# A vision block's tail: final layer norm in one pass or in two groups of tiles

## The edit

It touches the tail alone. Each of the two buffers is loaded by two transfers with a semaphore each (tiles 0 to 3, then 4 to 6). GpSimd waits for a group's two pieces before it adds that group's tiles. VectorE aggregates group 0 after the statistics of tile 3, and forms its reciprocal and offset after those of tile 4. ScalarE takes the root of variance plus epsilon with epsilon as the activation's bias, and normalises tiles 0 to 3, then takes the root of group 1, and normalises tile 4; VectorE normalises tiles 5 and 6. One store goes out per group.

```diff
-NY_DVE = 4
+GROUPS = (slice(0, 4), slice(4, NY))
@@ SyncE
             for k, (to, rows) in enumerate(((y, y_even), (y_2, y_odd))):
                 sp.wait_ge(y_add[k], 16 * (E // 2 - 1))
-                sp.dma_start(to[:, :, :], rows.rearrange("(p t) d -> p t d", t=NY)).then_inc(y_in[k], 16)
+                for g, part in enumerate(GROUPS):
+                    sp.dma_start(to[:, part, :], rows.rearrange("(p t) d -> p t d", t=NY)[:, part, :]).then_inc(y_in[k][g], 16)
             out_rows = out.rearrange("(p t) d -> p t d", t=NY)
-            for part, done in ((slice(0, NY_DVE), y_norm), (slice(NY_DVE, NY), y_norm_act)):
-                sp.wait_ge(done, part.stop - part.start)
-                sp.dma_start(out_rows[:, part, :], y_n[:, part, :]).then_inc(y_out, 16)
+            sp.wait_ge(y_norm_act, GROUPS[0].stop)
+            sp.dma_start(out_rows[:, GROUPS[0], :], y_n[:, GROUPS[0], :]).then_inc(y_out, 16)
+            sp.wait_ge(y_norm, NY - GROUPS[1].start - 1)
+            sp.wait_ge(y_norm_act, GROUPS[0].stop + 1)
+            sp.dma_start(out_rows[:, GROUPS[1], :], y_n[:, GROUPS[1], :]).then_inc(y_out, 16)
@@ ScalarE
-            act.wait_ge(y_var, 1)
-            act.activation(std2[:, 1, :], std2[:, 0, :], ACT.Sqrt).then_inc(y_std, 1)
+            def root_y(g):
+                act.wait_ge(y_var, g + 1)
+                act.activation(std2[:, 0, GROUPS[g]], mv2[:, GROUPS[g], 1], ACT.Sqrt, bias=cst[0:YT, C_EPS:C_EPS + 1])\
+                    .then_inc(y_std, 1)
+            def normalise_y(t):
+                act.activation(y_n[:, t, :], y[:, t, :], ACT.Identity, bias=std2[:, 2, t:t + 1],
+                               scale=std2[:, 1, t:t + 1]).then_inc(y_norm_act, 1)
+            root_y(0)
             act.wait_ge(y_rstd, 1)
-            for t in range(NY_DVE, NY):
-                act.activation(...)
+            for t in range(GROUPS[0].stop):
+                normalise_y(t)
+            root_y(1)
+            act.wait_ge(y_rstd, 2)
+            normalise_y(GROUPS[1].start)
@@ GpSimd
-            pool.wait_ge(y_in[0], 16)
-            pool.wait_ge(y_in[1], 16)
-            for t in range(NY):
-                pool.tensor_tensor(y[:, t, :], y[:, t, :], y_2[:, t, :], ALU.add).then_inc(y_pair, 1)
+            for g, part in enumerate(GROUPS):
+                pool.wait_ge(y_in[0][g], 16)
+                pool.wait_ge(y_in[1][g], 16)
+                for t in range(part.start, part.stop):
+                    pool.tensor_tensor(y[:, t, :], y[:, t, :], y_2[:, t, :], ALU.add).then_inc(y_pair, 1)
@@ VectorE (add_y and count_y hold the adds and bn_stats of before)
+            def aggregate_y(g):
+                for t in range(GROUPS[g].start, GROUPS[g].stop):
+                    last = dve.bn_aggr(mv2[:, t, :], bn2[:, t, :])
+                last.then_inc(y_var, 1)
+            def scale_y(g):
+                part = GROUPS[g]
+                dve.wait_ge(y_std, g + 1)
+                link(dve.reciprocal(std2[:, 1, part], std2[:, 0, part]))
+                dve.scalar_tensor_tensor(std2[:, 2, part], mv2[:, part, 0], -1.0, std2[:, 1, part], ALU.mult, ALU.mult)\
+                    .then_inc(y_rstd, 1)
+            add_y(0)
+            for t in range(1, NY):
+                add_y(t)
+                last = count_y(t - 1)
+                if t == GROUPS[0].stop:
+                    link(last)
+                    aggregate_y(0)
+                if t == GROUPS[0].stop + 1:
+                    scale_y(0)
+            link(count_y(NY - 1))
+            aggregate_y(1)
+            scale_y(1)
+            for t in range(GROUPS[1].start + 1, NY):
+                dve.tensor_scalar(y_n[:, t, :], ...).then_inc(y_norm, 1)
```

More of the change, by code:

```diff
@@ L191, in build @@
         mv2 = sb("mv2", [YT, NY, 2])
-        std2 = sb("std2", [YT, 4, NY])
+        std2 = sb("std2", [YT, 3, NY])
         y_n = sb("y_n", [YT, NY, D])
@@ L236, in build @@
         y_add = [sem(n) for n in ("y_add_even", "y_add_odd")]
-        y_in = [sem(n) for n in ("y_in_even", "y_in_odd")]
+        y_in = [[sem(f"y_in_{n}{g}") for g in range(2)] for n in ("even", "odd")]
         x_psum, xT_ready, gu_done, gu_rest, silu_ready, h_ready, down_done, out_ready = (sem(n) for n in (
@@ L1030, in _ @@
             act.copy(o_hi[:, :], o_exp[:, (E - 2) % OUTS, :]).then_inc(o_hi_ready, 1)
-            act.wait_ge(y_var, 1)
-            act.activation(std2[:, 1, :], std2[:, 0, :], ACT.Sqrt).then_inc(y_std, 1)
-            act.wait_ge(y_rstd, 1)
-            for t in range(NY_DVE, NY):
-                act.activation(y_n[:, t, :], y[:, t, :], ACT.Identity, bias=std2[:, 3, t:t + 1],
-                               scale=std2[:, 2, t:t + 1]).then_inc(y_norm_act, 1)
+            def root_y(g):
[6 more added lines that the diff above has]
+            root_y(0)
+            act.wait_ge(y_rstd, 1)
+            for t in range(GROUPS[0].stop):
[3 more added lines that the diff above has]
+            normalise_y(GROUPS[1].start)
         @block.gpsimd
@@ L1470, in _ @@
             weigh(E - 1)
[L1472 to L1490, removed]
+            def add_y(t):
+                dve.wait_ge(y_pair, t + 1)
+                dve.wait_ge(last_psum, t + 1)
+                dve.tensor_tensor(y[:, t, :], y[:, t, :], bank[Y_BANKS[t]][0:YT, 0:D], ALU.add).then_inc(y_sum, 1)
@@ new lines, in count_y @@
+            def count_y(t):
+                dve.wait_ge(y_sum, t + 1)
+                return dve.bn_stats(bn2[:, t, :], y[:, t, :])
+            def aggregate_y(g):
[8 more added lines that the diff above has]
+                    .then_inc(y_rstd, 1)
@@ new lines, in _ @@
+            add_y(0)
[11 more added lines that the diff above has]
+            for t in range(GROUPS[1].start + 1, NY):
+                dve.tensor_scalar(y_n[:, t, :], y[:, t, :], mv2[:, t, 0:1], std2[:, 1, t:t + 1],
```

## What the kernel has to compute

```python
y = jnp.zeros((n, d), x.dtype).at[topk_ids.reshape(-1)].add(out.reshape(-1, d))
y = y.reshape(b, l, d)
return y + shared                     # shared: the expert that every token passes
...
h = _layernorm(h + ffn, axis=-1)      # (x - mean) / sqrt(var + 1e-05)
```

## Where the time went without the edit

| | before |
|---|---|
| median of 3 runs | 226.13 us (225.78 to 226.35) |
| the profiled execution's own time | 225.45 us |
| its span in the trace | 223.6 us |
| mean granted TensorE clock | 0.985 |
| busy: PE, DVE, ACT, POOL | 206.3, 143.1, 97.9, 93.6 us |
| last TensorE matmul ends | 214.0 us |

### Profiler output for the unedited kernel

The page is one execution under the profiler, slowest core; times in us unless marked ns, Lnnn a source line. Parts: engine busy times, 40 slices in busy tenths (PEclk is TensorE's granted clock), DMA queues, the critical chain, the costliest instruction groups (busy, mean ns, idle before and its releaser), DMA issues.

```text
span 223.6 us, 5027 instructions
## 1 busy us (share of the span) xinstructions
PE 206.3 (92%) x1942; PEld 173.5 (78%) x1942; DVE 143.1 (64%) x340; ACT 97.9 (44%) x219; POOL 93.6 (42%) x113
## 2 busy tenths in 40 slices
PE   7999999978989999999999999999999999999920
PEld 3545554867879986558879999999999999999820
DVE  5353587989977983999535473837374647466482
ACT  2022464453444467334535545536362626364402
POOL 9011333966944200333287774423324242424060
PEclk9999999999999999999999999999999999999995
DMA  6999999100111112210146999999999991104403
GB/s 195 402 311 396 412 413 376 41 4 3 34 34 31 34 48 82 83 28 18 57 121 220 335 341 320 399 304 342 290 317 319 331 337 21 11 7 121 121 0 108
DMA packets 16661, 41.19 MB, mean 184 GB/s; under 512 B 3527, under 2 KB 8252, under 8 KB 16638
## 3 DMA queue, kind: packets, MB, share of 16 engines
q1 hardware_dynamic: 13932, 38.20, 48.2%
q0 software_dynamic: 2560, 2.66, 6.5%
q10 hardware_dynamic: 146, 0.01, 0.0%
HBM read 36.59 MB, written 3.66 MB: 180 GB/s over the span
## 4 chain that ended last, share of the span: by engine, by line
PE 79%; DVE 8%; DMA 5%; ACT 3%; issue 2%; POOL 0%; POOLq 0%; ACTq 0%; SPq 0%; DVEq 0%
PE banks L752 19%; PE banks L744 10%; PE banks L764 9%; PE banks L587 7%; PE banks L448 5%; PE banks L528 5%; PE banks L405 4%; PE banks L605 4%; PE banks L436 3%; PE banks L557 2%; PE banks L416 2%; DMA y_odd_rows<-o_exp,row_i 2%; DVE pT L1265 2%; DMA y<-y_odd_rows 2%; PE banks L511 2%
## 5 line engine op out<-in xcount | busy, mean ns | idle before, releaser
L752 PE MATMUL banks<-xT,w_sb 128*128 128x98 f32 x384 | 46.3, 277 | 0.0
L752 PEld LDWEIGHTS banks<-xT,w_sb 128*128 128x128 f32 x384 | 44.2, 192 | 0.9
L1437 DVE TENSOR_TENSOR hidT<-silu_g,banks 128x490 f32<-128x490 f32 (+2 forms) x32 | 13.5, 458 | 28.4 <-ACT silu_g L1002 28.4
L1002 ACT ACTIVATE silu_g<-banks 128x490 f32<-128x490 f32 (+2 forms) x32 | 12.6, 415 | 40.9 <-PE banks L752 40.9
L1442 DVE TENSOR_TENSOR wd_lo<-w_sb,wd_hi 128x1152 fp32r<-128x1152 f32 x16 | 21.7, 1358 | 6.5 <-ACT wd_hi L1008 6.1
L1148 POOL DMA_INDIRECT y_odd_rows<-o_exp,row_i x7 | 16.6, 2374 | 18.3 <-DVE o_exp L1455 17.9
L744 PE MATMUL banks<-xT,w_sb 64*128 64x98 f32 x384 | 23.6, 275 | 0.5 <-ACT xT L993 0.5
L744 PEld LDWEIGHTS banks<-xT,w_sb 64*128 64x128 f32 x384 | 22.2, 188 | 1.5 <-issue 0.7
L1148 POOL DMA_INDIRECT y_even_rows<-o_exp,row_i x7 | 11.0, 1578 | 27.8 <-DVE o_exp L1455 22.6
L1138 POOL DMA_INDIRECT xg<-h_rows,row_i x16 | 18.2, 1138 | 9.7 <-DVE row_i L1417 5.1
L1008 ACT CAST wd_hi<-w_sb 128x1152 fp32r<-128x1152 f32 x16 | 18.4, 1149 | 4.4 <-PE banks L764 4.4
(11 more groups left out here) (188 smaller groups left out, 377.8 us busy)
## 6 DMA issues: line engine op xcount, KB each, us to landing
w_sb<-w_exp SPq DMA_DIRECT2D x16, 1728.0 KB, 9.5
x_sb<-x SPq DMA_DIRECT2D x6, 392.0 KB, 6.1
wproj_sb<-w_proj SPq DMA_DIRECT2D x2, 396.0 KB, 6.3
h_rows<-h SPq DMA_DIRECT2D x8, 73.5 KB
y_even_rows<-h SPq DMA_DIRECT2D x8, 73.5 KB
y_odd_rows<-y_base SPq DMA_DIRECT2D x2, 294.0 KB
y<-y_even_rows SPq DMA_DIRECT2D x1, 588.0 KB, 4.0
y<-y_odd_rows SPq DMA_DIRECT2D x1, 588.0 KB, 4.0
```

The lines of the kernel that those rows point to most:

```text
L752: last = pe.matmul(gate_at(e, f, up), w_sb[:, e % WRING, w0:w0 + 128], xT[:, e % 2, 0:CAP], start=False, stop=(close and f == f1 - 1))
L1437: dve.tensor_tensor(hidT[:, hidden(e, h)], silu_g[:, hidden(e, h)], group_at(e, h, 1), ALU.mult)\
```

## Timing with the edit

The kernel needs nearly the same time, 0.3% less.

| | before | after |
|---|---|---|
| median of 16 runs each | 225.51 us (225.01 to 226.43) | 224.87 us (224.01 to 225.69) |
| ratio to before (95% interval) | 1 | 0.997 (0.9957 to 0.9982) |
| span of the profiled execution | 223.6 us | 223.5 us |
| start to the issue of the odd load | 208.32 us | 209.06 us |
| issue of the odd load to the end | 15.28 us | 14.44 us |

The change gained 0.64 us, between 0.4 and 1.0 us by the interval. The two profiled spans differ by 0.1 us only, because the part ahead of the tail, where both kernels do the same, took 0.74 us longer in the profiled run of after. The tail alone is 0.84 us shorter. So all that follows counts from the issue of the odd rows' load (the odd load), and not from the span's start; the tail is the time from that issue to the end of the span.

A forecast was written before the change was run, and what follows sets the result against it. The prediction took ScalarE's queue of four first-group tiles to bound the tail. From 226.13 us it took 0.65 for the earlier last store issue and 0.55 for that store's faster landing: about 224.9 us, range 224.3 to 225.8.

The forecast's parts named there:

- The sum: Whole kernel: 226.13 us less 0.65 (earlier last store issue) and 0.55 (faster last store), about 224.9 us.
- fourth step: Last store, 252 KB: no longer queues behind 336 KB, so it takes 2.4 us instead of 3.0, 0.55 us gained.
- First step: Odd rows' load: first piece lands after 3.0 us against 3.98, so GpSimd can start 0.95 us earlier.
- Second step: VectorE's stream: first group's aggregation, reciprocal and offset add about 0.85 us; last statistics still end near 217.1.
- Third step: ScalarE's four tiles until about 218.3 delay the second root; last store issued about 219.55 against 220.2, 0.65 us gained.
- the first sentence: Tail: claims nothing is left there but the last transfers, VectorE, GpSimd and ScalarE.
- Epsilon: Root in the tail: epsilon's 0.18 us is no longer on the path, since ScalarE's four tiles bound it.
- The way to a slower kernel: Tail: both pieces land together at 212.3, last issue at 220.5, store still 3.0 us, about 226.4 us; slower 0.06.

## Review

### Why the prediction had the direction right and the gain twice too large

**The main cause.** The kernel is faster because the odd rows' first four tiles land 3.3 us after the load's issue where the whole buffer took 3.98: GpSimd starts 0.67 us earlier, and all behind it ends earlier. With the loads split alone, the tail from that issue to the end fell from 15.28 to 14.66 us; the whole change reaches 14.44. With all but the split loads it was 15.20. Of the 0.84 us, 0.67 are the load and 0.17 all the rest. These are readings of one trace for each kernel, and they agree with each other; the medians alone could not tell the two apart (ratio 0.9976, 0.995 to 1.0001, with the loads split alone, and 0.9982, 0.9962 to 1.0002, with all but that).

**The sum.** Forecast were 1.2 us less (226.13 to 224.9 us); measured were 0.64 us less in the medians (ratio 0.997, 0.9957 to 0.9982) and 0.84 us in the traced tails. The time of 224.87 us lies beside the forecast 224.9 only since the kernel before, timed again along with it, took 225.51 us and not 226.13. The size of the gain was missed by half, outside the interval. The chance of 0.74 for a gain over 0.3% was too bold too: the measured ratio lies on that bound. Three small slips stand in the sum: 3.98 less 3.0 is 0.98 and not 0.95, 3.0 less 2.4 is 0.6 and not 0.55, and the last store of before was issued at 220.28 and not at 220.2. They do not explain the miss. The miss is the fourth step, which gave 0.11 us of its 0.55.

**First step: the first piece lands 0.95 us earlier.** The direction held, the size was 0.67 us. The estimate of 3.0 us for the first 336 KB leaned on a store of that size that took 2.7; the load took 3.3 in the trace.

**Second step: VectorE's stream has no slack, so its early start is eaten.** Right. Its last statistics ended 8.89 us after the odd load's issue against 8.91 before. The first group's aggregation and scales, put in between, cost 0.65 us and not 0.85, which cancelled against the first step's error.

**Third step: ScalarE's four tiles hold up the second group's root, and the last store is issued 0.65 us earlier.** Right: 11.23 us after the odd load's issue, as forecast, against 11.96 before, 0.73 us. The variances were ready at 218.29 and the root began at 218.95. With the root moved ahead of two of those tiles, the last store was issued 7.50 us after GpSimd's start instead of 7.78. The two groups brought this issue no earlier than one pass does: with split loads, epsilon as the root's bias and the layer norm over all seven tiles at once, the last store was issued 11.17 us after the odd load.

**Fourth step: the last store no longer queues behind the first, lands in 2.4 us instead of 3.0, and gives 0.55 us.** This is the step that failed. The store took 2.8 us, and of the 0.84 us by which the tail is shorter only 0.11 are left for it behind the 0.73 of the earlier issue. With the first store left out, the same store landed in 2.4 us, so the size was right and the assumption of an empty queue was wrong: the first store, issued 1.2 us before and 2.7 us long, was still under way. The step should have compared the gap between the issues, 1.25 us by its own numbers, with the landing time of the first. How the first store slows the second is not shown. The Trainium skill states in "DMA: Bandwidth & Descriptors", section "Queues, rings and completion order", that a transfer's completion signal is written by each DMA engine only after all earlier writes of that engine. That order alone does not account for the delay here: in the trace of the change the first store, issued at 219.07, had landed at about 221.8 us, and the last one, issued at 220.29, would by its 2.4 us have landed at 222.7 and not at 223.1. That the early first store is worth something all the same was measured too: held back until all tiles were normalised, it made the last store land in 3.0 us and the tail about half a microsecond longer.

**What the first sentence left out.** The prediction had TensorE out of the tail, and the text ahead of it has the change act after the last expert's product. In the trace of the change TensorE's last product runs from 212.25 to 214.70, beside GpSimd's additions, and VectorE's additions need it too. They waited for GpSimd there (1.65 us in front of the first), so the omission cost nothing.

**Epsilon.** The forecast left it off the path, since ScalarE's queue bounds. In the one-pass form, where it is on the path, it took the tail from 14.66 to 14.55 us, 0.1 us and not the 0.2 of VectorE's add, because the root took 0.30 us instead of 0.21. The Trainium skill, "ScalarE: Activation LUTs", section "What ACT_TABLE_LOAD costs", gives about 93 ns for each operand that is read per partition, as this bias is, and the 0.09 us of the trace agree. The root also reads the variances from another buffer and with a stride now, and no run separates the two.

**The way to a slower kernel** that the prediction named, both pieces landing together, did not come about: the pieces landed 3.3 and 3.5 us after their issues, and the second issue came 0.35 us behind the first, so they landed half a microsecond apart. GpSimd did its seven tiles in 3.87 us without a gap.

**What stays open.** The medians gave 0.64 us and the two traced tails 0.84. Their difference lies within the interval. The part ahead of the tail varies from execution to execution (last section), and one profiled execution of each kernel cannot show whether the change touches it.

### What to carry to other kernels

Where a consumer goes through a buffer tile by tile, split the load where the first piece keeps it busy until the second lands; here that was four fifths of the gain, for two more issues. Splitting the work behind it into groups needs slack in the engines that carry the first group's extra instructions: here both VectorE's stream and ScalarE's queue stood in the second group's way and gave back what the early store won. With the second group's root moved ahead of two of the tiles in ScalarE's queue, a quarter of a microsecond came back. And a transfer is not free of its predecessor because that was issued earlier: here the first store landed 2.7 us after its issue, and a store issued 1.2 us behind it still paid 0.4 us. How far behind it would pay nothing, no run shows.

### What the runs showed of the hardware

- A load of 336 KB landed in 3.3 to 3.5 us and one of 588 KB in 4.0 to 4.1; a store of 336 KB landed in 2.7 and one of 252 KB alone in 2.4. The Trainium skill's fit for transfers issued by GpSimd ("DMA: Bandwidth & Descriptors", section "Anatomy of one DMA — SWDGE (gpsimd) path") is about 2.0 us plus the bytes at 436 GB/s. An estimate by it gives 2.8, 3.4, 2.8 and 2.6 us for these, which SyncE issued: near for the stores, 0.5 to 0.7 us short for the loads.
- The last store of 252 KB took 3.0 us when issued 0.37 us behind the one of 336 KB, 2.9 us when 0.48 us behind, 2.8 and 2.9 us in two runs when 1.22 us behind, and 2.4 us alone.
- The start of the kernel varies between executions more than the change is worth. The issue of the odd load lay between 207.95 and 210.44 us in eight profiled runs. In the two extreme ones the difference is there after 13 us, in the patch embedding's first products, which need `x_sb` (timeline of TensorE, 0 to 14 us; first with the second group's root earlier, then with the loads split alone):

```profile
4.25 1.71 PE L408 MATMUL banks<-x_sb,wp_sb 128*128 128x392 f32 x4
5.89 0.88 PE L419 MATMUL banks<-x_sb,wp_sb 128*64 128x196 f32 x8
...
9.78 1.58 PE L408 MATMUL banks<-x_sb,wp_sb 128*128 128x392 f32 x4
```

```profile
4.95 2.98 PE L407 MATMUL banks<-x_sb,wp_sb 128*128 128x392 f32 x4 [0.69 <-DMA x_sb<-x]
7.86 1.58 PE L418 MATMUL banks<-x_sb,wp_sb 128*64 128x196 f32 x8
...
12.36 1.58 PE L407 MATMUL banks<-x_sb,wp_sb 128*128 128x392 f32 x4
```

The third product starts 2.58 us later in the second, against 2.49 us between the two odd loads. The wait for `x_sb` makes 0.70 us of it. The rest is in TensorE's own time: the same four matmuls take 2.98 us instead of 1.71, and the next eight 1.58 instead of 0.88. The granted clock reads 1.00 for these stretches in both profiles, so the rows do not name the reason. A tail is therefore compared from an event at its own start.
